# AdaLN transformer layer on eight cores: four modulation rows formed by VectorE row products in place of TensorE matmuls

**Profiler page.** One profiled execution on the slowest core, in us unless ns is written; L12 is line 12 of the kernel. 1 busy time (PEld: TensorE's weight loads), 2 busy tenths in 40 slices (PEclk: granted clock), 3 DMA queues, 4 the chain that ended last, 5 costly groups with the idle time before them and its releaser, 6 DMA issues. The chain is left out here.

```text
span 256.2 us, 5358 instructions; the slowest of 8 cores (252.4 to 256.2 us)
## 1 busy us (share of the span) xinstructions
PE 245.2 (96%) x1942; PEld 238.7 (93%) x1942; DVE 172.8 (67%) x391; ACT 148.7 (58%) x395; POOL 140.7 (55%) x152
## 2 busy tenths in 40 slices
PE   7899999999999999999999998969999999999994
PEld 7799999999999999999999998969999899999993
DVE  3355788878877678879977876496746684333364
ACT  2258788888888667767485682923455233222231
POOL 3225598888884625525344439868647834333320
PEclk9979999999999999999999999997999999999999
DMA  6998224365470000220200002041200001000001
GB/s 149 306 292 313 90 91 156 90 160 168 118 205 10 0 1 3 82 84 1 84 0 0 4 0 74 12 130 43 75 3 0 0 3 41 4 0 4 1 0 41
DMA packets 5786, 18.17 MB, mean 71 GB/s; under 512 B 896, under 2 KB 1408, under 8 KB 5632
## 3 DMA queue, kind: packets, MB, share of 16 engines
q1 hardware_dynamic: 5616, 17.84, 22.9%
q10 hardware_dynamic: 144, 0.00, 0.0%
HBM read 17.31 MB, written 0.52 MB: 70 GB/s over the span
## 5 line engine op out<-in xcount | busy, mean ns | idle before, releaser
L1392 POOL TENSOR_TENSOR wsum_lo<-wsum,wsum_hi 128x256 fp32r<-128x256 f32 (+1 forms) x24 | 22.2, 927 | 38.2 <-ACT wsum_hi L860 38.2
L1072 DVE TENSOR_REDUCE negmax<-ps_s 128x2 f32<-128x512 f32 x32 | 21.9, 688 | 15.5 <-PE ps_s L137 15.4
L1383 POOL TENSOR_TENSOR qk_lo<-raw_chunk,qk_hi 128x512 fp32r<-128x512 f32 x16 | 20.7, 1294 | 11.9 <-ACT qk_hi L820 11.9
L1415 POOL TENSOR_TENSOR first_weighted<-glu,weightT 128x256 f32<-128x256 f32 x14 | 11.3, 809 | 28.8 <-DVE glu L1199 28.8
L860 ACT CAST wsum_hi<-wsum 128x256 fp32r<-128x256 f32 (+1 forms) x24 | 11.5, 478 | 23.2 <-DVE wsum L1087 23.2
L843 ACT ACTIVATE probs<-ps_s,negmax 128x256 f32<-128x256 f32 x48 | 22.5, 473 | 3.4 <-DVE negmax L1072 3.4
L1383 POOL TENSOR_TENSOR vo_lo<-raw_chunk,vo_hi 128x512 fp32r<-128x512 f32 x16 | 20.7, 1296 | 5.8 <-ACT vo_hi L820 5.8
L1383 POOL TENSOR_TENSOR late_lo<-raw_chunk,late_hi 128x512 fp32r<-128x512 f32 x16 | 21.9, 1389 | 0.0
L904 ACT CAST v_hi<-second_weighted 128x256 fp32r<-128x256 f32 x14 | 5.7, 406 | 24.9 <-POOL second_weighted L1415 23.6
L1204 DVE TENSOR_TENSOR v_lo<-second_weighted,v_hi 128x256 fp32r<-128x256 f32 x14 | 9.4, 671 | 15.8 <-ACT v_hi L904 15.8
L135 PE MATMUL ps_o<-values_hi,vo_hi 128*128 128x256 f32 x64 | 18.4, 287 | 0.3 <-POOL values_lo L1396 0.3
(11 more groups left out here) (290 smaller groups left out, 1025.9 us busy)
## 6 DMA issues: line engine op xcount, KB each, us to landing
raw_chunk<-heads SPq DMA_DIRECT2D x15, 512.0 KB, 5.5
raw_chunk<-ffn SPq DMA_DIRECT2D x12, 512.0 KB, 4.2
mod_rest_sb<-mod_rest SPq DMA_DIRECT2D x1, 1024.0 KB, 11.8
x_sb<-x_tok SPq DMA_DIRECT2D x2, 256.0 KB, 3.3
mod_first_sb<-mod_first SPq DMA_DIRECT2D x1, 512.0 KB, 8.0
raw_chunk<-heads SPq DMA_DIRECT2D x2, 256.0 KB, 8.3
x2T<-x_chan SPq DMA_DIRECT2D x1, 512.0 KB, 13.2
yT<-y_out SPq DMA_DIRECT2D x4, 128.0 KB, 1.8
```

The lines of the kernel that those rows point to most:

```text
L1072: nc.vector.tensor_reduce(negmax[:, j * QT:(j + 1) * QT], ps_s[j][:].rearrange("p (q s) -> p q s", q=QT), AX.X, ALU.max, negate=True).then ...
L1383: nc.gpsimd.tensor_tensor(lo, source, hi.bitcast(F32), ALU.subtract).then_inc(w_lo_ready, 1)
L1392: nc.gpsimd.tensor_tensor(wsum_lo[:, columns(i)], flat[:, columns(i)], wsum_hi[:, columns(i)].bitcast(F32), ALU.subtract).then_inc(wsum_lo ...
L1415: nc.gpsimd.tensor_tensor(target[:], glu[k][:], weightT[b][:, k, :], ALU.mult).then_inc(weighted[k], 1)
```

**Starting point.**

| what | number |
|---|---|
| measured time, 3 runs | 257.44 us median (257.19 to 258.11) |
| the profiled execution | 257.98 us, span 256.2 us on core 6 |
| spans of the eight cores | 252.4 to 256.2 us |
| mean granted TensorE clock, cores 0 and 1 / 3, 4 and 6 | 0.999, 0.999 / 0.987, 0.985, 0.986 |
| busy share TensorE, VectorE, ScalarE, GpSimd | 96%, 67%, 58%, 55% |
| VectorE's idle time ahead of the 32 maxima of the scores | 15.5 us |
| TensorE granted clock on core 6, 14 to 16 us / 20 to 22 us | 0.50 / 1.00 |
| TensorE's wait for the first modulation weights, ahead of 9.73 us | 0.99 us |

**Task.**

```python
mod = (_silu(L0_c) @ L0_wmod).reshape(L0_c.shape[0], 6, 1, -1)
sa, ca, ga, sb, cb, gb = (mod[:, 0], mod[:, 1], mod[:, 2], mod[:, 3], mod[:, 4], mod[:, 5])
ga = (2 * (ga >= 0) - 1) * jnp.maximum(jnp.abs(ga), 0.25)
gb = (2 * (gb >= 0) - 1) * jnp.maximum(jnp.abs(gb), 0.25)
h = _layernorm(x, axis=-1) * (1 + ca) + sa
x = x + ga * _L0_attn_ref(h, L0_attn_w_qkv, L0_attn_w_o)
h = _layernorm(x, axis=-1) * (1 + cb) + sb
x = x + gb * _L0_ffn_ref(h, ...)
```

**Modification.** The host hands over the later four rows' weights with the output channel on the partitions. TensorE spreads silu(c) over all partitions with four transposes of a broadcast column (`spread_silu`), ScalarE copies the result to SBUF, and VectorE then forms each of 16 columns of the later rows (4 rows, 2 channel tiles, 2 samples) as one product of 128 x 256 elements with an accumulated sum. Three of the 16 run behind the last `split_pair_lo` ahead of step 0, two each in steps 0 to 5, behind the first sample's maximum, and one in step 6. The 32 TensorE instructions go, and so does VectorE's copy; the addition of 1 moves into `gates`. TensorE's warm-up ahead of the token transposes is 10 matmuls, the spreading, and 8 matmuls, in place of 16 matmuls.

```diff
@@ -27,10 +27,9 @@
 ROOT_SCALE = DH ** -0.25
 
 
-MOD_TILES = [range(0, 2), range(2, 6), range(6, 8)]
-
-
 SA, CA, GA, SB_, CB, GB = range(6)
+REST = [(row, k, b) for row in (GA, SB_, CB, GB) for k in range(KT) for b in range(NB)]
+REST_AT_ENTRY, REST_OF_STEP = 3, 2
 
 
 CHUNK = 1024
@@ -231,7 +230,7 @@
         x_sb = start.sb("x_sb", [P, NB * QT, D])
         h32_room = start.sb("h32_room", [P, KT, TOK])
         w_first = start.sb("mod_first_sb", [P, KT, 2 * D])
-        w_rest = start.sb("mod_rest_sb", [P, KT, 4 * D])
+        w_rest = start.sb("mod_rest_sb", [P, 4 * KT, D])
         start.again()
         raw += [start.sb(f"raw_chunk{RAW + r}", [P, CHUNK]) for r in range(BORROWED)]
         start.again()
@@ -247,6 +246,7 @@
         h2_32 = sb("h2_32", [P, KT, S])
         h2_hi = [sb(f"h2_hi{r}", [P, KT, S], F32R) for r in range(NB)]
         h2_lo = [sb(f"h2_lo{r}", [P, KT, S], F32R) for r in range(NB)]
+        silu_rows, mod_terms = xn, h2_32
         stats2, meanvar2 = sb("ln2_stats", [P, QT, 6]), sb("ln2_meanvar", [P, QT, 2])
         vareps2, rstd2 = sb("ln2_vareps", [P, QT]), sb("ln2_rstd", [P, QT])
         logits, rest = sb("logits", [P, QT, EXPERTS]), sb("logits_rest", [P, QT, EXPERTS])
@@ -272,7 +272,6 @@
         ps_q, ps_k, ps_v, ps_c = m.ps("ps_q"), m.ps("ps_k"), m.ps("ps_v"), m.ps("ps_c")
         ps_s = [m.ps(f"ps_s{j}") for j in range(NB)]
         ps_o = [m.ps(f"ps_o{b}") for b in range(NB)]
-        ps_mod = ps_v, ps_o[0]
         xnT = [ps_s[k][:] for k in range(KT)]
         h_hi_by_k = [h_hi[:, k, :] for k in range(KT)]
         ps_x1, ps_x3 = [ps_k, ps_q], [ps_s[1], ps_c]
@@ -298,7 +297,8 @@
         raw_loaded = [sem(f"raw_loaded{r}") for r in range(RAW + BORROWED)]
         w_hi_ready, w_lo_ready = sem("w_hi_ready"), sem("w_lo_ready")
         silu_ready_c, mod_ready = sem("silu_c_ready"), sem("mod_ready")
-        mod_copied, mod_rest_copied = sem("mod_copied"), sem("mod_rest_copied")
+        silu_spread, silu_rows_ready = sem("silu_spread"), sem("silu_rows_ready")
+        mod_copied, rest_ready, scale_ready = sem("mod_copied"), sem("mod_rest_ready"), sem("second_scale_ready")
         gate_step, gates_ready = sem("gate_step"), sem("gates_ready")
         stats_ready, moments = sem("stats_ready"), sem("moments")
         vareps_ready, rstd_ready = sem("vareps_ready"), sem("rstd_ready")
@@ -441,16 +441,23 @@
                     nc.tensor.matmul(ps_q[:, 0:P], ones[:], ones[:], start=True, stop=True)
 
 
-            def modulation(part, w, tiles):
-
-                for n in tiles:
+            def spread_silu():
+
+                for b in range(NB):
                     for k in range(KT):
-                        last = nc.tensor.matmul(ps_mod[part][:, n * NB:(n + 1) * NB], w[:, k, n * P:(n + 1) * P], silu_c[:, k, :],
+                        at = b * D + k * P
+                        last = nc.tensor.transpose(ps_k[:, at:at + P], silu_c[:, k, b:b + 1].broadcast_to([P, P]), ident[:])
+                last.then_inc(silu_spread, 1)
+
+            def modulation():
+
+                for n in range(2 * KT):
+                    for k in range(KT):
+                        last = nc.tensor.matmul(ps_v[:, n * NB:(n + 1) * NB], w_first[:, k, n * P:(n + 1) * P], silu_c[:, k, :],
                                                 start=(k == 0), stop=(k == KT - 1))
                 last.then_inc(mod_ready, 1)
 
             def turn_tokens():
-                pe.wait_ge(ident_ready, 1)
                 for t in range(NB * QT):
                     pe.wait_ge(xn_ready, t + 1)
                     for k in range(KT):
@@ -530,8 +537,6 @@
 
             def project_out(i):
 
-                if i == 0:
-                    pe.wait_ge(mod_rest_copied, 2)
                 pe.wait_ge(values_hi_ready, i + 1)
                 pe.wait_ge(values_lo_ready, i + 1)
                 h, _, _ = STEPS[i]
@@ -699,16 +704,17 @@
                         last.then_inc(out_ready, 1)
 
 
-            warm_up(16)
+            warm_up(10)
+            pe.wait_ge(silu_ready_c, 1)
+            pe.wait_ge(ident_ready, 1)
+            spread_silu()
+            warm_up(8)
             turn_tokens()
-            pe.wait_ge(silu_ready_c, 1)
             pe.wait_ge(mod_first_loaded, 16)
-            modulation(0, w_first, range(2 * KT))
+            modulation()
             warm_up(5)
             project_first()
             project_values(0)
-            pe.wait_ge(mod_rest_loaded, 16)
-            modulation(1, w_rest, MOD_TILES[0])
             pe.wait_ge(ones_r_ready, 1)
             for i in range(NSTEPS):
                 if i < FULL - 1:
@@ -727,8 +733,6 @@
                     lora_a(0, 1)
                 if i >= 1:
                     column_sums(i - 1)
-                if i < 2:
-                    modulation(1, w_rest, MOD_TILES[i + 1])
                 if i >= 2:
                     project_values(i - 1)
                     project_out(i - 2)
@@ -864,6 +868,7 @@
                 act.wait_ge(xn2T_ready, q + 1)
                 if q == 0:
                     act.wait_ge(gates_ready, 2)
+                    act.wait_ge(scale_ready, 1)
                 for k in range(KT):
                     nc.scalar.activation(h2_32[:, k, :], ps_p[:, k * S:(k + 1) * S], ACT.Identity,
                                          scale=modT[:, CB, k, q:q + 1], bias=modT[:, SB_, k, q:q + 1]).then_inc(h2_ready, 1)
@@ -916,9 +921,11 @@
             act.dma_start(c_chan_sb[:], c_chan).then_inc(c_chan_loaded, 16)
             act.wait_ge(c_chan_loaded, 16)
             nc.scalar.activation(silu_c[:], c_chan_sb[:], ACT.Silu).then_inc(silu_ready_c, 1)
+            act.wait_ge(silu_spread, 1)
+            nc.scalar.copy(silu_rows[:].rearrange("p b d -> p (b d)"), ps_k[:]).then_inc(silu_rows_ready, 1)
             split_hi(("qk", 0))
             act.wait_ge(mod_ready, 1)
-            rows = [ps_mod[0][:, n * KT * NB:(n + 1) * KT * NB] for n in range(2)]
+            rows = [ps_v[:, n * KT * NB:(n + 1) * KT * NB] for n in range(2)]
             nc.scalar.copy(modT[:, SA].rearrange("p k b -> p (k b)"), rows[SA]).then_inc(mod_copied, 1)
             nc.scalar.activation(modT[:, CA].rearrange("p k b -> p (k b)"), rows[CA], ACT.Copy, bias=1.0).then_inc(mod_copied, 1)
             act.wait_ge(mod_copied, 2)
@@ -1043,15 +1050,20 @@
                 nc.vector.tensor_tensor(h_lo[:, k, :], xnT[k], h_hi[:, k, :].bitcast(F32), ALU.subtract).then_inc(h_lo_ready, 1)
 
 
-            def copy_modulation():
-                dve.wait_ge(mod_ready, 4)
-                rows = modT[:].rearrange("p r k b -> p (r k b)")[:, 2 * KT * NB:]
-                nc.vector.tensor_copy(rows, ps_mod[1][:, 0:4 * KT * NB]).then_inc(mod_rest_copied, 1)
-                dve.wait_ge(mod_rest_copied, 1)
-                nc.vector.tensor_scalar(modT[:, CB], modT[:, CB], 1.0, None, ALU.add).then_inc(mod_rest_copied, 1)
+            def rest_of_modulation(first, last):
+
+                for n in range(first, min(last, len(REST))):
+                    row, k, b = REST[n]
+                    if n == 0:
+                        dve.wait_ge(mod_rest_loaded, 16)
+                        dve.wait_ge(silu_rows_ready, 1)
+                    at_least(dve, rest_ready, n - 1)
+                    nc.vector.scalar_tensor_tensor(mod_terms[:, n % 2, :], w_rest[:, (row - GA) * KT + k, :], 1.0, silu_rows[:, b, :], ALU.mult, ALU.mult,
+                                                   accum_out=modT[:, row, k, b:b + 1]).then_inc(rest_ready, 1)
 
             def gates():
-                dve.wait_ge(mod_rest_copied, 2)
+                dve.wait_ge(rest_ready, len(REST))
+                nc.vector.tensor_scalar(modT[:, CB], modT[:, CB], 1.0, None, ALU.add).then_inc(scale_ready, 1)
                 for n, row in enumerate((GA, GB)):
                     nc.vector.tensor_scalar(gate_sign[:, n], modT[:, row], 0.0, 2.0, ALU.is_ge, ALU.mult).then_inc(gate_step, 1)
                     nc.vector.scalar_tensor_tensor(gate_abs[:, n], modT[:, row], -1.0, modT[:, row], ALU.mult, ALU.max).then_inc(gate_step, 1)
@@ -1273,12 +1285,15 @@
             split_h_lo(1)
             split_pair_lo(0, 0)
             split_pair_lo(0, 1)
+            rest_of_modulation(0, REST_AT_ENTRY)
             for i in range(NSTEPS):
                 since = i - LAST_STEP_OF[0]
                 if i >= 2:
                     weigh_values(i - 2)
                 for j in batches(i):
                     maximum(i, j)
+                    if i < FULL and j == 0:
+                        rest_of_modulation(REST_AT_ENTRY + REST_OF_STEP * i, REST_AT_ENTRY + REST_OF_STEP * (i + 1))
                 for n in SPLIT_EARLY[i]:
                     split_pair_lo(n, batches(n)[0])
                 if 2 <= i < POOL_VALUES + 2:
@@ -1303,8 +1318,6 @@
                     spread_choices(0)
                 for j in others or [first]:
                     weigh_rows(i, j)
-                if i == 1:
-                    copy_modulation()
```

(4 more changed lines are left out.)

**Forecast.** The prediction took TensorE, busy 96% of the span, as the bound. About 0.8 us gained by step 2, less 0.2 us for VectorE, left 0.6 us; with 0.2 us at the start, 257.44 - 0.6 - 0.2 gave 256.6 us, range 255.4 to 257.7 us.

**After the run.** New time over old: 1.0283, so slower.

The kernel after takes 265.0 to 266.6 us against 257.2 to 259.4 us before. The ratio is 1.0283, with a 95% interval of 1.0240 to 1.0326: slower by 2.8%, about 7 us. In some executions of this and of the later kernels one die ran at a lower granted clock than the other; times and ratios here are of the undisturbed executions, of which the two kernels with changed operands have one each, and the trace of the second of these two is read on a core that was not disturbed.

The account below looks back on a forecast made before the run.

Parts of the forecast that it names:

- The step that failed: the price of a product: On VectorE, 16 products at about 0.48 us each, priced by the like-shaped `wsum`: 7.7 us, with 0.2 us taken off the gain.
- That most products fit into VectorE's idle time: Ahead of the maxima, 15.5 us idle take most of 7.7 us; three before step 0 nearly fill the gap there.
- That most of the matmuls' 3.5 us hides a wait: On TensorE up to step 2, removing 32 instructions exposes waits, so of 3.5 us about 0.8 us is gained.
- The way to lose that was named: VectorE delays `wsum` or the values about 0.4 us per step, 2 to 6, and warm-up delays first modulation rows: 258.8 us.
- The start: Longer warm-up uses part of TensorE's 0.99 us wait, may spare some cores half clock near 14 us; weighed at 0.2 us.

**Why the prediction was wrong.**

The prediction gave 256.6 us, 0.8 us less than before; the kernel took 265.0 to 266.6 us, 2.8% more than before.

**The main cause.** The 16 row products read both operands, the weights and the spread silu(c), from SBUF, and GpSimd, which splits weights into high and low parts at the same time, reads two SBUF operands as well. The two engines then work in turn: a product took 0.41 us while GpSimd was idle and mostly 1.40 to 1.50 us while it worked, 1.219 us in the mean, 18.9 us for the sixteen. With the second operand in PSUM for nine of them, and row sums with one SBUF operand in place of the other seven, each took 0.41 us and the kernel 257.92 us, inside the range of the kernel before (256.7 to 259.4 us in the runs beside it). With nine in PSUM and seven unchanged it took 261.83 us. So the turn-taking is the loss, and the number of instructions is not.

TensorE's clock is not the cause either. These are the spans of the cores whose mean granted clock was 0.997 or more, from all executions of each kernel in which the cores were recorded:

| kernel | cores | span, us |
|---|---|---|
| before | 26 | 251.8 to 253.8 |
| after | 6 | 260.8 to 261.2 |
| nine products with one operand in PSUM | 9 | 256.2 to 257.2 |
| all sixteen with one operand in SBUF | 14 | 252.6 to 253.9 |
| products left out | 27 | 252.6 to 254.2 |

The Trainium skill, in "SBUF — State Buffer", section "Who interferes with whom", says: "A DVE instruction with two SBUF inputs contends with a GpSimd instruction that reads SBUF" (DVE is VectorE). The traces agree, with 0.41 us against 1.50 us, and with GpSimd's splits at 1.47 instead of 1.28 us when a product came between two of them.

**The step that failed: the price of a product.** The prediction took 0.48 us for each, the time of `wsum`, VectorE's weighting of the attention rows, 7.7 us in all. It took only 0.2 us off the gain for that; the kernel after is 7.7 us slower than the same kernel with the products left out (265.35 against 257.65 us, medians). `wsum` in steps 0 to 7 has the same operation and shape, but reads one of its tensors from PSUM, and it kept 0.48 us in the trace whatever GpSimd did. Shape was the wrong thing to match; where the operands lie was the right one. The trace before had such a row: `v_lo`, a split in the feed-forward part, 128 x 256 with both operands in SBUF, beside GpSimd's work. Its rows in the kernel before (least, median, greatest ns), and one such split beside GpSimd (start, length, what):

```profile
L1204 DVE TENSOR_TENSOR v_lo<-first_weighted,v_hi x14: 414/416/1501, 154.9 to 245.9; 128x256 fp32r<-128x256 f32 x14
L1204 DVE TENSOR_TENSOR v_lo<-second_weighted,v_hi x14: 415/621/1569, 160.1 to 247.9; 128x256 fp32r<-128x256 f32 x14
...
182.28 2.72 POOL L1383 TENSOR_TENSOR late_lo<-raw_chunk,late_hi 128x512 fp32r<-128x512 f32 x2
...
183.78 1.51 DVE L1204 TENSOR_TENSOR v_lo<-both_weighted,v_hi 128x256 fp32r<-128x256 f32 x1
```

The same 0.41 us, and the same 1.5 us, were there to be read before the change. On the page the hint was a mean of 671 ns for 256 elements, where another split of VectorE's (`pair_lo`), with 512 elements and one operand in PSUM, has a mean of 687 ns in the same trace.

**That most products fit into VectorE's idle time** failed with it. The prediction set 7.7 us of products against the 15.5 us of idle time ahead of all 32 maxima of the scores. The products stand in steps 0 to 6, and the 14 maxima of these steps have only 8.3 us of it (kernel before, 17 to 69 us: count, busy time, mean ns, idle time before):

```profile
L1072 DVE TENSOR_REDUCE negmax<-ps_s 128x2 f32<-128x512 f32 x14 | 9.5, 687 | 8.3 <-PE ps_s L137 8.3
```

Sixteen instructions of 0.41 us do fit there; 18.9 us do not. The idle time ahead of the 32 maxima fell from 15.5 to 8.0 us. TensorE waited 3.34 us for the scores of step 1, where 1.09 us remain with the products left out, and 0.7 to 1.0 us for the low part of the values in each of steps 2 to 5. With one SBUF operand in each, the waits for the values were 0.3 us, as before the change.

**That most of the matmuls' 3.5 us hides a wait** held. With the products left out altogether, TensorE waits 2.4 us for `wsum` and 0.5 us for the low part of head 1's queries and keys, and the ratio to the kernel before is 0.9984 (0.9946 to 1.0023). The forecast of 0.8 us for this part lies in that interval, and so does nothing at all: the removal has no gain that these runs can show, so there was none to pay for the products with.

**The way to lose that was named**, VectorE's fuller steps delaying `wsum` or the values by about 0.4 us in each of steps 2 to 6, which gave 258.8 us, pointed at the right wait. But 0.4 us a step was about half of the 0.7 to 1.0 us measured in steps 2 to 5, and the long wait ahead of the scores of step 1 was missing.

**The start**, where the longer warm-up was to spare some cores a stretch at the 1.2 GHz level near 14 us, for 0.2 us of gain, is not shown to gain anything. In the profiled execution before, four of eight cores (3, 4, 6 and 7) fell to a granted clock of 0.50 between 10 and 18 us; after the change none did, but with the same warm-up four did with nine products in PSUM, and two with the products left out. That is one execution each. The size was read rightly as over 1 us: before, core 7 had this stretch and no other and spanned 254.4 us, against 252.4 and 252.8 us of cores 0 and 1, which had none. The 256.2 us of core 6, though, hold a second stretch, at 172 to 178 us.

After the change seven of eight cores fell at about 24 to 32 us instead, behind a wait of TensorE of 3.3 to 3.4 us for `wsum`; core 0 had the same wait and stayed at 1.00. With the products left out, where that wait is 1.09 us, no core fell from 24 to 32 us. So the lengthened products seem to have cost most cores a stretch at half clock; as the early one was absent, the slowest core's mean granted clock is 0.986 before and after.

**What to carry to other kernels.**

Price a new VectorE instruction from a row whose operands lie in the same memories and that runs beside the same GpSimd work, and look at the least and greatest length, not the mean: a group that jumps between 0.41 and 1.50 us, as here, is waiting for something beside it. Count the idle time only where the new work will stand: 8.3 of the 15.5 us here. Where GpSimd works steadily, give VectorE's elementwise work at most one SBUF tensor, the other from PSUM, or put it where GpSimd is known to be idle. And before moving work off a busy engine, see which wait that work hides; here 3.5 us of matmuls stood in front of 2.9 us of waits.

**What the runs showed of the hardware that was not expected.**

- An instruction with two SBUF operands is not slow by itself: 0.41 us beside an idle GpSimd, the same as with one operand in PSUM (0.408 to 0.417 us).
- Beside a working GpSimd its length follows from when it starts: all thirteen such products ended 0.27 to 0.30 us behind the GpSimd instruction that was running, whether they took 0.75 or 1.50 us.
- The order of the work can shield such an instruction. In the later steps `wsum` reads `probs` and `half_sum`, both from SBUF, and keeps 0.483 to 0.488 us: in all sixteen cases after the change GpSimd was idle beside it, and its next work at 88.47 us waited, by way of ScalarE, for the result of the `wsum` at 87.47 us.
- Accumulating the sum is nearly free: the accumulator read behind each product took 0.08 us and ran beside the next instruction (both start at 19.16 us).
